# Gathered blocks combined between the shared tiles of chunk 3, Q and K stacked by one queue, and softmax denominators spread by a DMA

### What is the reference?

```python
x = x + 0.5 * L0_ffn(layernorm(x))      # 8 experts, top 2, and a shared expert of width 352
x = x + L0_attn(layernorm(x))           # 16 heads of 16, causal, ALiBi
x = x + 0.5 * L0_ffn(layernorm(x))
x = x + 0.5 * L1_ffn(layernorm(x))      # 8 experts, top 2, and a gated shared expert of width 704
x = x + L1_attn(layernorm(x))           # 16 heads of 16, low-rank updates on the weights
x = x + 0.5 * L1_ffn(layernorm(x))
# attention: softmax(q k^T / 4 + bias) v, then Wo; ffn: silu(x Wg) * (x Wu), then Wd
```

### What was edited?

In the feed-forward phases, `combine` of blocks 8 to 15 moves in between the shared tiles of chunk 3, two blocks behind each tile from the second on; what is left comes after the last tile, and the shared result of chunk 3 is added last. In attention, GpSimd no longer issues the K stacking: SyncE issues Q and K. GpSimd clears the second half of the stacks later, once the first maxima are stacked. The denominators are spread by a SyncE DMA from the kept heads (4 rows, each read 32 times) into a new tile `den`; the matmul and its selection matrix go, TensorE no longer waits for the inversion before it writes `misc`, the inversion moves from slot 3 of a group to slot 5, and the output projection from slots 7 and 9 to slots 9 and 11 of a chunk.

```diff
-OUT_SLOTS = (7, 9)
+OUT_SLOTS = (9, 11)
...
+                    if t >= 1:
+                        for k in range(min(HB + 2 * (t - 1), NB), min(HB + 2 * t, NB)):
+                            combine(k)
                 if not last:
                     ln.split_lo(dve, sh.bank, B, 1)
-                for k in range(HB, HB + TT):
+                for k in range(min(HB + 2 * (T - 1), NB), NB):
                     combine(k)
+                dve.wait_ge(combined, NB)
                 add_shared(B - 1)
-                dve.wait_ge(added, B)
-                for k in range(HB + TT, NB):
-                    combine(k)
...
-                sp.wait_ge(cleared, 1)
-                stack_rows(sp, 0, 0, 0)
-                stack_rows(sp, 0, 0, 1)
+                sp.wait_ge(cleared, 2)
+                for mt in range(KT):
+                    for which in range(2):
+                        stack_rows(sp, which, 0, mt)
+                def spread_den(m):
+                    sp.wait_ge(heads_kept, m + 1)
+                    if m > 0:
+                        sp.wait_ge(den_log, m)
+                    sp.dma_start(den[:], heads[HD::32].unsqueeze(1).to_broadcast([HG, 32, S])).then_inc(den_made, 16)
                 stack_max(0)
                 for b in range(B):
                     for g in range(G):
+                        if b > 0 or g > 0:
+                            spread_den(G * b + g - 1)
                         if b < B - 1 or g + 1 < G:
                             stack_max(G * b + g + 1)
...
                         if b < B - 1 and g < KT:
-                            stack_rows(sp, 0, b + 1, g)
+                            for which in range(2):
+                                stack_rows(sp, which, b + 1, g)
+                spread_den(G * B - 1)
...
-                for mt in range(KT):
-                    stack_rows(pool, 1, 0, mt)
+                pool.wait_ge(max_stacked, 64)
                 set_rows(1)
...
-                        if b < B - 1 and g < KT:
-                            stack_rows(pool, 1, b + 1, g)
...
-                    pe.matmul(misc[:], den_sel[:], heads[:], start=True, stop=True).then_inc(den_made, 1)
...
-                        if t % 8 == 3 and m > 0:
-                            misc_free(m + 1, m - 1, norms_before(b, t))
-                            spread_den(m - 1)
...
-                    act.wait_ge(den_made, m + 1)
-                    act.activation(rden[:], misc[:], ACT.Ln).then_inc(den_log, 1)
+                    act.wait_ge(den_made, 16 * (m + 1))
+                    act.activation(rden[:], den[:], ACT.Ln).then_inc(den_log, 1)
...
-                        if t % 8 == 3 and m > 0:
+                        if t % 8 == 5 and m > 0:
                             invert_den(m - 1)
```

More of the change, by code:

```diff
@@ L378, in _ @@
                         sp.wait_ge(combined, TT * (c + 1))
+                        if c == B - 1:
+                            sp.wait_ge(added, B)
                         sp.dma_start(out[:, TT * c:TT * (c + 1)], sh.x[:, TT * c:TT * (c + 1)]).then_inc(stored, 16)
@@ L967, in attention_phase @@
         bo = sb("bo", [P, D], F32)
-        den_sel = sb("den_sel", [P, P], F32)
         if causal:
@@ L986, in attention_phase @@
         heads = sb("heads", [P, S], F32)
+        den = sb("den", [P, S], F32)
         rden = sb("rden", [P, S], F32)
@@ L1106, in _ @@
                     sp.dma_start(ahead[:], dram["ahead"]).then_inc(mask_loaded, 16)
-                for dst, src in ((wo, dram["wo"][layer]), (bo, dram["bo"][layer]), (den_sel, dram["den_sel"])):
+                for dst, src in ((wo, dram["wo"][layer]), (bo, dram["bo"][layer])):
                     sp.dma_start(dst[:], src).then_inc(o_loaded, 16)
@@ L1127, in _ @@
                         if b == 0 and g == 0:
-                            sp.wait_ge(cleared, 3)
+                            sp.wait_ge(cleared, 4)
                         if b < B - 1 and g < KT:
-                            stack_rows(sp, 0, b + 1, g)
+                            for which in range(2):
+                                stack_rows(sp, which, b + 1, g)
+                spread_den(G * B - 1)
             @block.gpsimd
@@ L1154, in add_bo @@
                 def add_bo(b):
-                    pool.wait_ge(o_loaded, 48)
+                    pool.wait_ge(o_loaded, 32)
                     pool.wait_ge(ln.rows_made, ln.done + b + 1)
@@ L1269, in turn_max, with misc_free @@
                     ins.then_inc(max_turned, 1)
-                def misc_free(maxima, dens, norms):
+                def misc_free(maxima, norms):
                     if maxima:
                         pe.wait_ge(max_lo_made, maxima)
-                    if dens:
-                        pe.wait_ge(den_log, dens)
                     pe.wait_ge(ln.lo, KT * ln.done + norms)
[L1279 to L1283, removed]
-                    pe.matmul(misc[:], den_sel[:], heads[:], start=True, stop=True).then_inc(den_made, 1)
                 def output(unit, b, half):
                     out = use(unit)
+                    pe.wait_ge(o_loaded, 32)
                     for g in range(G):
@@ L1328, in _ @@
                     if n == 8:
-                        misc_free(0, 0, 2 * KT)
+                        misc_free(0, 2 * KT)
                         turn_max(0, unit - 3)
@@ L1362, in _ @@
                             attend(n // TT, n % TT)
-                        if t % 8 == 3 and m > 0:
-                            misc_free(m + 1, m - 1, norms_before(b, t))
-                            spread_den(m - 1)
                         if t % 8 == LAG and t <= last_slot(b):
-                            misc_free(m + 1, m, norms_before(b, t))
+                            misc_free(m + 1, norms_before(b, t))
                             turn_max(m + 1, unit_at(b, t) - 1)
                         if t in LN_SLOTS and b < B - 1:
-                            misc_free(m + 2, m, norms_before(b, t))
+                            misc_free(m + 2, norms_before(b, t))
                             ln.turn(pe, misc, b + 2, LN_SLOTS.index(t))
                 attend(G * B - 1, TT - 1)
-                misc_free(G * B, G * B - 1, KT * (B + 1))
-                spread_den(G * B - 1)
                 for half in range(2):
@@ L1472, in _ @@
                     merge(range(3 * KT))
-                    dve.wait_ge(o_loaded, 48)
+                    dve.wait_ge(o_loaded, 32)
                     merge(range(3 * KT, LORA_UNITS))
@@ L1524, in add_output @@
                     dve.tensor_tensor(xc, banks[unit % RING], xc, ALU.add).then_inc(a_taken, 1)
+                if causal:
+                    dve.wait_ge(alibi_hi_made, 1)
+                    dve.tensor_tensor(alibi_lo[:], alibi[:], alibi_hi[:].bitcast(F32), ALU.subtract).then_inc(alibi_made, 1)
                 unit = before
@@ L1529, in _ @@
                     unit += 1
-                if causal:
-                    dve.wait_ge(alibi_hi_made, 1)
-                    dve.tensor_tensor(alibi_lo[:], alibi[:], alibi_hi[:].bitcast(F32), ALU.subtract).then_inc(alibi_made, 1)
                 for half in range(2):
@@ L1696, in attention_layout @@
     a["ahead"] = np.concatenate([np.zeros((P, S - P)), NEG * ahead], 1)
[L1697 to L1700, removed]
     a["l_in"] = np.concatenate([inp[f"L1_attn_B{c}"] for c in "qkv"] +
```

### Where does the old version spend its time?

The page is one execution under the profiler, slowest core; times in us unless marked ns, Lnnn a source line. Parts: engine busy times, 40 slices in busy tenths (PEclk is TensorE's granted clock), DMA queues, the critical chain, the costliest instruction groups (busy, mean ns, idle before and its releaser), DMA issues. The chain is left out here.

```text
span 1825.3 us, 27806 instructions
## 1 busy us (share of the span) xinstructions
PE 1469.6 (81%) x8620; PEld 1094.3 (60%) x8620; DVE 1014.2 (56%) x2570; ACT 759.3 (42%) x1423; POOL 522.5 (29%) x474
## 2 busy tenths in 40 slices
PE   4589964899999867996668988468989998779996
PEld 3479953444444556896657988343344334668995
DVE  4755544555554275555555645367666661665553
ACT  2334431455454333443333444115655664433441
POOL 1541336021120254132354122330211202541133
PEclk9789986789998777999788999768999998979998
DMA  5234427225220223452331352253241301322543
GB/s 178 87 101 149 153 75 123 44 29 71 34 39 2 68 92 99 136 172 71 106 113 64 122 162 93 64 71 46 27 71 19 53 2 45 121 76 67 163 144 105
DMA packets 104345, 157.76 MB, mean 86 GB/s; under 512 B 17232, under 2 KB 77920, under 8 KB 104208
## 3 DMA queue, kind: packets, MB, share of 16 engines
q1 hardware_dynamic: 85328, 109.31, 21.3%
q0 software_dynamic: 18880, 46.69, 11.3%
HBM read 75.59 MB, written 54.53 MB: 71 GB/s over the span
## 5 line engine op out<-in xcount | busy, mean ns | idle before, releaser
L1415 ACT ACTIVATE a_probs<-pair_b 128x512 f32<-128x512 f32 (+3 forms) x512 | 234.5, 514 | 167.9 <-PE pair_b L1245 98.6
L408 POOL DMA_INDIRECT f_arena<-sorted_y,f_y_idx x128 | 123.4, 964 | 362.0 <-issue 189.1
L1238 PE MATMUL pair_b<-a_q_stack,a_k_stack 64*128 64x512 f32 (+3 forms) x512 | 190.6, 448 | 23.2 <-DMA a_q_stack<-a_max_lo 12.7
L396 POOL DMA_INDIRECT sorted_x<-rows,f_idx x128 | 128.4, 1003 | 179.0 <-DVE f_idx L768 143.5
L1225 PE MATMUL pair_a<-a_k_stack,a_q_stack 62*128 62x512 f32 (+3 forms) x334 | 148.4, 475 | 21.7 <-DVEq L1487 12.0
L68 PE MATMUL pair_a<-f_ws_hi,f_hid_hi 128*128 128x256 f32 x288 | 91.3, 317 | 70.8 <-DVE x L835 31.4
L632 ACT ACTIVATE f_hid_hi<-f_hid 128x512 fp32r<-128x512 f32 x72 | 45.5, 632 | 226.4 <-DVE f_hid L817 226.4
L68 PE MATMUL pair_b<-f_wr_hi,f_xt_hi 128*128 x384 | 137.3, 358 | 0.0
L1259 PE MATMUL bank<-a_probs,a_v_one 128*32 128x512 f32 (+3 forms) x1024 | 127.0, 572 | 5.3 <-ACT a_heads L1422 5.3
L68 PE MATMUL pair_b<-x_hi,f_ws_hi 128*128 128x512 f32 x288 | 130.0, 451 | 0.0
L70 PE MATMUL pair_b<-f_wr_hi,f_xt_lo 128*128 x384 | 129.4, 337 | 0.0
(11 more groups left out here) (244 smaller groups left out, 3746.8 us busy)
## 6 DMA issues: line engine op xcount, KB each, us to landing
f_arena<-sorted_x SPq DMA_DIRECT2D x192, 128.0 KB, 2.4
sorted_y<-f_hid SPq DMA_DIRECT2D x96, 256.0 KB
f_arena<-in_routed SPq DMA_DIRECT2D x32, 608.0 KB, 3.8
sorted_x<-zero SPq DMA_DIRECT2D x64, 128.0 KB, 1.7
a_q_stack<-a_qk_hi SPq DMA_DIRECT2D x64, 128.0 KB, 4.2
a_k_stack<-a_qk_hi POOLq DMA_DIRECT2D x64, 128.0 KB, 5.5
f_arena<-in_shared SPq DMA_DIRECT2D x18, 384.0 KB, 3.8
a_q_stack<-a_qk_lo SPq DMA_DIRECT2D x32, 128.0 KB, 5.1
```

What stands on the lines that cost most here:

```text
L396: pool.indirect_dma_start(out=sh.sorted_x[k // HB], out_offset=bass.IndirectOffsetOnAxis(ap=idx[:, s, k:k + 1], axis=0), in_=sh.rows[:, c ...
L408: pool.indirect_dma_start(out=got[:, k % GOT, s], out_offset=None, in_=sh.sorted_y[h], in_offset=bass.IndirectOffsetOnAxis(ap=y_idx[:, s, ...
L1238: ins = pe.matmul(ps_scores[n % RING][:, lo:S], stack[1][rows, b % 2, 2 * g + pair, k * P:(k + 1) * P], stack[0][rows, b % 2, 2 * g + pair ...
L1415: act.activation(probs[:, u % PROBS, half, lo:S], ps_scores[n % RING][:, lo:S], ACT.Exp, scale=float(HD) ** -0.5).then_inc(b_taken, 1)
```

### How fast was the old version?

| what | value |
|---|---|
| median of 3 runs (lowest to highest) | 1824.2 us (1821.38 to 1831.62) |
| the profiled execution, and its span | 1827.15 us, 1825.3 us |
| TensorE busy | 1469.6 us, 81% |
| VectorE busy | 1014.2 us, 56% |
| ScalarE busy | 759.3 us, 42% |
| GpSimd busy | 522.5 us, 29% |
| mean granted TensorE clock | 0.878 |

### Faster or slower?

Run time went up by 3.5%.

| kernel | median us (lowest to highest) | ratio to before, 95% interval |
|---|---|---|
| before, the runs beside it | 1822.79 (1818.69 to 1831.62) | |
| changed | 1889.26 (1875.39 to 1900.37) | 1.0354 [1.0275, 1.0433] |

A forecast was written before the change was run, and what follows sets the result against it. It took the chain of gathers and combines ending feed-forward phases, and a nearly full TensorE with denominator matmuls in attention, to bound the time. 20 + 18 - 6 - 3 = 29 us saved gave 1795 us, range 1770 to 1815.

The forecast's parts named there:

- the inversion three slots on has some 8 us, so ScalarE waits a little at twelve places, about 6 us in all: Attention: K's six SyncE issues, 3.8 us, precede some denominators; the inversion has some 8 us, so ScalarE's waits cost 6 us.
- The 8 us: Attention: the time put at some 8 us for the inversion three slots on, against K's issues ahead of the denominators.
- 3 us more for both ends together: End of each attention: a DMA of 2 to 3 us replaces a matmul, costing 3 us more in all.
- The rival named in the forecast: Attention: SyncE stacking delays denominators, ScalarE stalls over 4 us in 32 groups, VectorE awaits gathers; 1845 us; slower: 0.05.
- Its other half: The rival's claim that VectorE waits for gathers ahead of its tiles, part of what takes both gains away at 1845 us.
- The 18 us for the matmuls taken off TensorE: Attention: 32 denominator matmuls of 1.12 us are 36 us; half counted as saved, since VectorE and ScalarE are close behind.
- The 20 us for the combining: Four feed-forward phases: combining between tiles saves 6 us in the last and 4 to 5 us in those of three tiles.
- forecast 24: Last feed-forward phase: 16 unbroken gathers from 1785.4, a landing of 2.7 us and a combine of 1 us give about 1809.

### Why was the prediction wrong?

The forecast was 1795 us, 29 us saved; the kernel took 1889.26 us, 3.5% more than before.

**The main cause.** The denominators come too late for ScalarE's place in its stream. The DMA that spreads them needs about 7.0 us from its issue to the inversion, but ScalarE reaches the inversion about 4.2 us after the issue (the median of 30 groups, 2.0 to 7.0 us), stands there with exponentials behind it, and TensorE runs out of free score banks: its score loads wait 134.3 us for exponentials where they waited 40.7 us, and the attention phases take 806.4 us where they took 704.8 us. Moving only the inversion two slots later, with the same slow DMA, gave 1777.28 us, 0.973 of the kernel before. So the whole loss hangs on that one place in the order, as long as the DMA is this slow.

**The step that failed: "the inversion three slots on has some 8 us, so ScalarE waits a little at twelve places, about 6 us in all".** Both halves of this term were mis-sized. The 8 us were scaled from two slots with a projection in them, 5.5 us; in a group without projections ScalarE came from the issue to its inversion in 476.30 - 472.69 = 3.6 us. And the DMA was taken for one of 2 to 3 us (a store of the same 256 KB took 2.1 us); it takes 7.0 us, since it moves at 49 GB/s with 3.7 of 16 engines busy. The wait therefore came in 31 of 32 groups, not in 12, and was 105.2 us, not 6. In the last group of each attention phase ScalarE waited for the whole 7.0 us, where the forecast had 3 us more for both ends together.

**Why the DMA is slow.** The Trainium skill, in DMA: Bandwidth & Descriptors, section "Why a DMA increments its semaphore by 16 and not by 1", says that a DMA uses the largest number of engines up to 16 that divides the slowest dimension (sizes of 1 left out) of both sides. The source here is 4 rows, so by that rule it would be 4 engines. The trace agrees: a mean share of 0.23, 3.7 of 16 engines. But that is half the story. With the DMA cut into four whose source is one row repeated 32 times, 0.89 of the engines were busy at 27 GB/s (35 GB/s over the whole transfer), and the kernel took 1952.97 us. With the same four reading 16 equal rows twice each, the same bytes went at 94 GB/s, and it took 1801.27 us. So here one row read over and over held the engines up, more than having few engines did. What inside the chip does that, no run shows.

**The rival named in the forecast, half right.** It had ScalarE stall in all groups, at 1845 us, because the stacking on SyncE would hold the DMA up; it was given a chance of 0.05. The stall was there and the reason was not: with K's stacking back on GpSimd the kernel still took 1901.32 us. With the denominators back on TensorE, and the stacking left on SyncE, it took 1780.45 us, and attention 694.4 us against 704.8 us before. Its other half, that VectorE would wait for gathers and lose the gain of the combining, did not come (1791.44 us with the combining alone). And its 1845 us was not added up from its own stalls, 32 of over 4 us or 128 us in all; measured were 31 of 3.4 us in the mean.

**The 18 us for the matmuls taken off TensorE did not come.** The forecast counted on half of the 36 us (32 of 1.12 us) that the denominator matmuls took. With the DMA and the later inversion TensorE is busy for 582.5 us in attention, with the matmul for 602.9 us: 20 us less and not 36, at a granted clock of 0.81 and 0.87 in the two phases where it was 0.85 and 0.91. The phases take 697.6 and 694.4 us, since TensorE is idle instead: 115.1 us against 91.5 us, 24 us more. One wait accounts for 17 of these: TensorE's score matmuls wait for the stacked maxima for 29.8 us, 19 times, where with the matmul it was 12.8 us, 8 times. The maxima go out on SyncE's queue behind the DMA of the denominators; that this is what makes them late is likely, but no run shows it.

**The 20 us for the combining were there, and low.** Put in alone, it took 1791.44 us, 0.982 of before [0.9797, 0.9844], so 28 to 37 us. The gathers of the last phase ran without a break, as forecast: the last combine ended 23.7 us after the last results landed (forecast 24). In the phase ahead of the second attention more was saved than in the last phase, 18 us in the traces; before the change it ended with eight combines and the gathers between them after its last shared tile.

### What carries over to other kernels?

Before work moves from an engine to a DMA, count from the timeline how long the consumer's own stream takes from the issue to the wait, in the fastest stretch and not the slowest, and what stands ahead of the transfer in its queue; an engine that stands in order for a late transfer holds back all that is queued behind it. Price a broadcasting DMA by its source: how many engines it gets from its outermost dimension, and how many distinct rows they read, not by another transfer of the same bytes. If what the consumer makes is not needed at once, try a later place in its stream first: here it was worth more than a faster transfer, 1777.28 us against 1801.27 us. The two together were not run.

### What did the runs show of the hardware?

- Four DMAs, each of one row of SBUF read 32 times, kept nearly all DMA engines busy (share 0.89) and moved 27 GB/s, 35 GB/s in the mean of the transfer; one DMA of four rows read by about four engines (share 0.23) moved 49 GB/s; four DMAs of 16 rows each, read twice, moved 94 GB/s at a share of 0.58. Each time it was 256 KB in all, from SBUF to SBUF.
- The pauses cost twice. In the group shown TensorE stood from 477.50 to 481.16; the granted clock was 0.99 in the window before 480.20 and 0.50, 1.2 GHz, from there to 486.20, with TensorE busy again from 481.20 on. Over the attention phases it was 0.77 and 0.79 where it had been 0.86 and 0.90, and TensorE was busy for 20 us longer with 32 matmuls fewer.
